# Seven expert matrices loaded during the last image's search, and the experts' second bias made a product

## The chip, the cores and the metric

The kernel runs on one core of one Trainium2 chip. The metric is device time in microseconds, the median of several executions. The time before is 3960.35 us, the median of 3 runs that lie between 3957.94 and 3962.71.

## The reference

Sixteen images of 256 x 256 numbers pass through a small vision tower. All numbers are 32-bit floats.

- A wavelet stage splits each image three times, weights the bands and puts it together again. From here an image is 256 tokens of 256 values.
- Layer 0: attention with 16 heads of 16 values, causal, and a feed-forward layer with 1024 hidden values (weights stored as integers with scales).
- Layer 1 attention: 16 heads of 64 values, with relative positions among keys and values. Each row of scores is cut to its largest 64 of 256, which takes a search, and the result is mixed over three orders.
- Layer 1 experts, cut to what matters here:

```python
vals_t, idx_t = jax.lax.top_k(probs.transpose(0, 2, 1), K)      # 8 tokens for each of 32 experts
merged = jnp.einsum('bked,bke->bed', tok, vals)                 # one row per image and expert
h = jnp.einsum('bei,eih->beh', jnp.concatenate([merged, ones], -1), w1)   # w1[e]: 257 x 1024
h = jax.nn.gelu(h, approximate=False)
o = jnp.einsum('bej,ejo->beo', jnp.concatenate([h, ones], -1), w2)        # w2[e]: 1025 x 256
out_tok = jnp.einsum('beo,bke->bkeo', o, vals)                  # scattered back onto the 8 tokens
```

The last row of each `w2[e]` is a bias, since its input is one. An expert's two matrices without bias rows are 1 MB each (1,048,576 bytes), so the 32 experts have 64 of them.

## The kernel before

The program has three parts, each a block with a barrier between.

**First block.** The wavelet stage works on four images at a time. SyncE meanwhile loads everything that later layers need, in the list `loads` (24 transfers), the weights of layer 0 (`wqk0`, `fc1`, `fc2`, ...) and of layer 1's attention (`wqk1`, `wv1`, ...) among them.

**Second block, the turns.** Images are pipelined over turns: `turn(nxt, now, old)` does layer 0 of image `nxt`, the attention search of image `now`, and the end of image `old`. A turn steps through the 16 heads (`h`). VectorE does the search: eight rounds of `MAX8` and `MATCH_REPLACE8` for each of two row tiles of a head. In the last turns there is no `nxt`: `turn(None, 15, 14)` searches the last image, and `turn(None, None, 15)` finishes it. The order on each engine is written out by hand. SyncE issues all transfers of the search on one queue. In every head it writes the probabilities to memory (`att_write`) and reads them back skewed (`att_read`, tile `band`); for each pair of heads it writes products with the relative positions (`rel_write`) and reads them back skewed (`rel_read`, tile `rel_in`), the writes in even heads, the reads in odd ones. A transfer's wait is made by SyncE ahead of it, so the queue stands while it waits.

**Third block, the experts.** SyncE loads `w1` and `w2` of each expert into one of `WBUFS = 4` slots. A slot is free when TensorE's product with its last content is done:

```python
for e in range(E1):
    if e >= WBUFS:
        sp.wait_ge(up_ps, e - WBUFS + 1)
    load_up(e)
    if e >= WBUFS:
        sp.wait_ge(down_ps, e - WBUFS + 1)
    load_down(e)
```

After the loads of expert 4 come four transfers that copy the gates (512 KB each) to four groups of 32 partitions, in memory of `wqk1`. TensorE's order is: turn the hidden rows of expert e - 1 (`turn_hidden`), the first product of e (`up`), the second product of e - 1 (`down`). The products work on four column groups of 32, so that one expert's outer sum lies in four quarters of the partitions. VectorE moves results (`take`, `bias_up`, `keep`), ScalarE does the GELU and issues the write of an expert's output to `expert_scr` on its own queue.

**The end.** SyncE loads the tokens (`tok`, four times 1 MB), waits until all outputs are written, and reads them back with the experts along the partitions (`o_all`, four transfers, one for each quarter; it lies over two slots of `w1`). GpSimd adds the rows `b2_rows` of bias to the first quarter, one instruction per image. TensorE then scatters: a product of `gates` and `o_all` per image and half, which sums over quarters and experts alike. VectorE adds the tokens, and SyncE writes an image out. Before the first image TensorE waits for the gates, all four reads and GpSimd's first addition.

## Time and profile before

| what | value |
|---|---|
| median of 3 runs | 3960.35 us |
| the profiled execution's own time | 3958.93 us |
| its span on the core | 3957.2 us |
| VectorE busy | 3506.5 us (89%) |
| TensorE products busy | 2931.4 us (74%) |
| ScalarE busy | 1883.9 us (48%) |
| GpSimd busy | 1619.1 us (41%) |
| moved by DMA | 396.18 MB, mean 100 GB/s |

An engine's share is its busy time over the span, an average over three blocks with different limits. Times inside the profile are counted from the span's start. The third block begins at 3713.1 us. In the rows, `w_all` holds the slots of `w1` and also `o_all`; `w` is a slot of `w2`, `wqk` holds the gates in the third block.

### The profile page before, as it was taken

How to read it: one execution, taken by the hardware profiler on the slowest of the kernel's cores; microseconds unless marked ns; L12 is line 12 of the kernel's file. 1: busy time of each engine (PE TensorE's matmuls, PEld its weight loads, DVE VectorE, ACT ScalarE, POOL GpSimd, SP SyncE). 2: the span in 40 equal slices, each digit the busy share in tenths (PEclk: the TensorE clock that was granted, in tenths of full speed). 3: DMA queues.
4: the chain of work that ended last, by engine and by line, in shares of the span. 5: the costliest groups of instructions: out<-in, count | busy, mean ns of one | idle time of the engine just before them, and what ended most of it. 6: DMA issues, size and time to landing. Idle time of an engine off the chain costs nothing. (4 is left out here: it accounts for less than half of the span.)

```text
span 3957.2 us, 65818 instructions
## 1 busy us (share of the span) xinstructions
PE 2931.4 (74%) x18040; PEld 1944.4 (49%) x18040; DVE 3506.5 (89%) x14527; ACT 1883.9 (48%) x5767; POOL 1619.1 (41%) x2758
## 2 busy tenths in 40 slices
PE   0367787878787878878787888787888878764465
PEld 0245555555555555555555555555555555542223
DVE  7519999999999999999999999999999999999112
ACT  0135555555645555555555555645555555543000
POOL 0123444444445454444444444445444444443101
PEclk9868988988897988888988888897888888887676
DMA  6002222222222222222222222222222222222599
GB/s 206 27 27 74 88 85 80 87 89 84 81 90 86 88 79 91 75 91 83 89 85 80 87 89 78 87 90 80 94 80 91 74 91 85 89 90 73 160 383 317
DMA packets 362023, 396.18 MB, mean 100 GB/s; under 512 B 88851, under 2 KB 350518, under 8 KB 359734
## 3 DMA queue, kind: packets, MB, share of 16 engines
q1 hardware_dynamic: 357046, 387.78, 30.3%
q10 hardware_dynamic: 4608, 4.20, 0.3%
q8 instruction: 145, 2.38, 0.2%
q14 instruction: 224, 1.84, 0.2%
HBM read 202.62 MB, written 189.27 MB: 99 GB/s over the span
## 5 line engine op out<-in xcount | busy, mean ns | idle before, releaser
L1550 DVE MAX8 top<-work 128x8 f32<-128x256 f32 x3584 | 1328.0, 412 | 0.0
L1558 DVE MATCH_REPLACE8 work<-top,work 128x256 f32<-128x256 f32 x3072 | 1232.3, 408 | 0.0
L835 POOL TENSOR_TENSOR scores<-scores,rel_in 128x512 f32<-128x512 f32 x256 | 325.5, 1293 | 563.2 <-ACT scores L1242 486.6
L848 POOL TENSOR_SCALAR probs<-probs,rsum 128x256 f32<-128x256 f32 x512 | 239.5, 480 | 582.1 <-DVE rsum L1576 550.5
L1377 ACT ACTIVATE probs<-scores,nmax 128x256 f32<-128x256 f32 x512 | 231.7, 501 | 376.6 <-POOL nmax L815 376.1
L1242 ACT ACTIVATE probsT<-bank 128x384 f32<-128x384 f32 (+1 forms) x512 | 277.1, 546 | 198.9 <-PE bank L962 118.4
L1172 PE MATMUL bank<-probsT,av 128*64 128x256 f32 x2048 | 289.9, 406 | 86.0 <-ACT av L1242 83.4
L840 POOL TENSOR_SCALAR probs<-probs,rsum 128x128 f32<-128x128 f32 (+1 forms) x512 | 222.0, 452 | 315.5 <-DVE rsum L1494 315.3
L1127 PE MATMUL bank<-xnT,wqk 128*128 128x256 f32 x1024 | 320.7, 469 | 30.5 <-ACT xnT L1242 30.5
L1568 DVE SCALAR_TENSOR_TENSOR probs<-scores,top,probs 128x256 f32<-128x256 f32 x512 | 286.5, 596 | 23.1 <-DVE top L1550 1.4
L1127 PEld LDWEIGHTS bank<-xnT,wqk 128*128 128x128 f32 x1024 | 235.8, 241 | 80.3 <-issue 35.7
L1139 PE MATMUL bank<-ident,probs 128*128 128x128 f32 x1024 | 180.9, 305 | 125.8 <-POOL probs L848 84.8
L1251 ACT ACTIVATE probs<-probs,nmax 128x128 f32<-128x128 f32 (+1 forms) x512 | 233.2, 473 | 69.7 <-DVE nmax L1486 69.6
L962 PE MATMUL bank<-ident,probs 128*128 128x128 f32 x768 | 164.6, 333 | 131.3 <-ACT yT L1291 123.3
L824 POOL TENSOR_TENSOR lowT<-probsT,upper 128x256 f32<-128x256 f32 (+1 forms) x256 | 148.2, 600 | 239.0 <-ACT probsT L1242 239.0
L1558 DVE MATCH_VALUE_LOAD work<-top,work 128x8 f32 x3072 | 234.5, 76 | 0.0
L1172 PEld LDWEIGHTS bank<-probsT,av 128*64 128x64 f32 x2048 | 128.0, 140 | 204.6 <-ACT av L1242 124.8
L1139 PEld LDWEIGHTS bank<-ident,probs 128*128 128x128 f32 x1024 | 136.7, 157 | 180.4 <-POOL probs L848 93.0
L1547 DVE MAX8 top<-scores 128x8 f32<-128x256 f32 x512 | 191.7, 416 | 37.8 <-SPq L747 37.3
L1154 PE MATMUL bank<-ident,band 128*128 128x128 f32 x512 | 101.8, 334 | 161.0 <-issue 128.7
L1558 DVE MATCH_REPLACE8 work<-top,scores 128x256 f32<-128x256 f32 x512 | 205.5, 409 | 0.0
L1242 ACT ACTIVATE scores<-bank 128x512 f32<-128x512 f32 x256 | 139.0, 597 | 136.7 <-PE bank L1108 136.7
(207 smaller groups left out, 6718.8 us busy)
## 6 DMA issues: line engine op xcount, KB each, us to landing
rel_scr<-rel_sb SPq DMA_DIRECT2D x256, 383.0 KB, 2.5
rel_in<-rel_scr SPq DMA_DIRECT2D x256, 256.0 KB, 3.2
att_scr<-probs SPq DMA_DIRECT2D x256, 256.0 KB, 2.2
w_all<-in_w SPq DMA_DIRECT2D x32, 1024.0 KB, 14.3
w<-in_w SPq DMA_DIRECT2D x32, 1024.0 KB, 12.7
band<-att_scr SPq DMA_DIRECT2D x256, 127.0 KB, 2.4
img<-in_x SPq DMA_DIRECT2D x4, 1024.0 KB, 5.0
h_tok<-img SPq DMA_DIRECT2D x4, 1024.0 KB, 3.9
```

The costliest lines, as they stand in the source:

```text
L835: pool.tensor_tensor(s, s, flat(rel_in[:, f % 2]), ALU.add).then_inc(s1_ready, 1)
L840: ins = pool.tensor_scalar(e, e, rsum0[:, t, h:h + 1], 1.0, ALU.mult, ALU.mult)
L848: ins = pool.tensor_scalar(probs1[:, h % SLOTS, t, :], probs1[:, h % SLOTS, t, :], rsum1[:, h % 2, t:t + 1], 1.0, ALU.mult, ALU.mult)
L1127: ins = pe.matmul(bank[2][:, i * T:(i + 1) * T], wqk1[:, c, at:at + P], src[:, c, :], start=(c == 0), stop=(c == NC - 1))
L1139: ins = pe.transpose(bank[4][:, kc * T + t * P:kc * T + (t + 1) * P], probs1[:, x % SLOTS, t, kc * P:(kc + 1) * P], ident[:, :])
L1172: ins = pe.matmul(outs[i], v, probsT1[:, i, kc, :], start=(kc == 0), stop=(k > 0 and kc == NT - 1))
L1242: act.activation(dst, src, ACT.Copy, **kw).then_inc(done, 1)
L1251: ins = act.activation(e, e, ACT.Exp, bias=nmax0[:, h % SLOTS0, t:t + 1], scale=-1.0, accum_out=sum0[:, t, h:h + 1])
L1377: ins = act.activation(probs1[:, h % SLOTS, t, :], scores[:, h % SLOTS, t, :], ACT.Exp, bias=nmax1[:, h % 2, t:t + 1])
L1550: last[t] = ch.step(dve.max(top[:, h % 2, t, r, :], src))
L1558: last[t] = ch.step(dve.match_replace(work[:, t, :], top[:, h % 2, t, r, :], src, NEG))
L1568: ins = dve.scalar_tensor_tensor(out=probs1[:, h % SLOTS, t, :], in0=scores[:, h % SLOTS, t, :], scalar=top[:, h % 2, t, ROUNDS - 1, 7:8], ...
```

## The change

It has four parts.

- `WBUFS` becomes 5, and seven of the ten slots get other places: slots of `w1` in `fc1`, `wqk0` and two thirds of a tile `spare`; slots of `w2` in `fc2`, `wv1` and the last third of `spare`. `spare` (24 KB per partition) also holds what were tiles of their own: `img` and `junk` of the first block, `big`, `v0`, `probs0` and `probsT0` of the turns. All of these, and `fc1`, `fc2`, `wqk0`, `wv1`, are last used before the last image's search, `big` at its beginning (`v1_moved`).
- In `turn(None, 15, 14)` SyncE issues the first seven matrices (`EARLY = 7`: both of experts 0 to 2, and `w1` of expert 3), one at the end of each odd head from 1 to 13. The third block starts with `w2` of expert 3. The gates now follow the loads of expert 5.
- `b2_rows` is loaded in the first block. TensorE adds the bias in `down`: one more product, which takes row e of the identity, repeated over 32 columns, times `b2_rows`, into the first quarter. GpSimd's additions and the wait for them go.
- `o_all` is a tile of its own, so SyncE does not wait for the last first product before the reads.

```diff
@@ -55,7 +55,9 @@
 
 E1, HID, K1 = 32, 1024, 8
 NH = HID // P
-WBUFS = 4
+WBUFS = 5
+EARLY = 7
+SPARE = 3 * NH * C
 GRP = 32
 QUARTERS = P // GRP
 BLOCKS = NH // QUARTERS
@@ -151,6 +153,31 @@
         xn2 = sb("xn2", [P, NT, C])
         xnT = sb("xnT", [P, NC, T])
         merged = sb("merged", [P, NC, E1, GRP])
+        b2_rows = sb("b2_rows", [E1, C])
+        spare = sb("spare", [P, SPARE])
+
+
+        def as_w1(x):
+            return x.rearrange("p (c n) -> p c n", c=NC)
+
+        def as_w2(x):
+            return x.rearrange("p (c n) -> p c n", c=NH)
+
+        def third(i):
+            return spare[:, i * NH * C:(i + 1) * NH * C]
+
+        w1 = [fc1[:, :, :], wqk0[:, :, :], as_w1(third(0)), as_w1(third(1))]
+        w2 = [fc2[:, :, :], as_w2(flat(wv1)), as_w2(third(2))]
+        w1_loaded = [sem(f"w1_loaded{i}") for i in range(WBUFS)]
+        w2_loaded = [sem(f"w2_loaded{i}") for i in range(WBUFS)]
+
+        def load_up(sp, e):
+            sp.dma_start(w1[e % WBUFS], A["w1"][e, 0:C, :].rearrange("(c p) n -> p c n", p=P))\
+                .then_inc(w1_loaded[e % WBUFS], 16)
+
+        def load_down(sp, e):
+            sp.dma_start(w2[e % WBUFS], A["w2"][e, 0:HID, :].rearrange("(c p) n -> p c n", p=P))\
+                .then_inc(w2_loaded[e % WBUFS], 16)
 
         s_load = sem("weights_loaded")
         s_const = sem("consts_ready")
@@ -184,6 +211,7 @@
             (gate[:, :, :], A["gate_w"].rearrange("(c p) n -> p c n", p=P)),
             (gate_b[:, :], A["gate_b"].rearrange("(a n) -> a n", n=1)),
             (b1_all[:, :, :], A["b1"]),
+            (b2_rows[:, :], A["w2"][:, HID, :]),
         ]
 
         with ExitStack() as stage:
@@ -198,12 +226,12 @@
             wdet = [None] + [ssb(f"wdet{j}", [P, 3, 3 * BR * C >> 2 * j]) for j in (1, 2, 3)]
             wapp = ssb("wapp", [P, BR * C >> 6])
             dbias = ssb("dbias", [P, 10])
-            img = ssb("img", [P, 2, BR, C])
+            img = spare[:, 0:2 * BR * C].rearrange("p (a k c) -> p a k c", a=2, k=BR)
             lo = ssb("lo", [P, BR * C // 2])
             hi = ssb("hi", [P, BR * C // 2])
             app = [None] + [ssb(f"app{j}", [P, BR * C >> 2 * j]) for j in (1, 2, 3)]
             det = [None] + [ssb(f"det{j}", [P, 3, BR * C >> 2 * j]) for j in (1, 2, 3)]
-            junk = ssb("junk", [P, 3 * BR * C // 4])
+            junk = spare[:, 2 * BR * C:3 * BR * C]
             dots = ssb("dots", [P, 10])
             logit = ssb("logit", [P, 10])
             top3 = ssb("top3", [P, 3])
@@ -622,15 +650,19 @@
                 return stage.enter_context(nc.sbuf_tensor(name, shape, dt))
 
 
-            big = ssb("big", [P, NF, T])
+            big = third(0).rearrange("p (f n) -> p f n", f=NF)
             qkT0, hid = big, big
             v1_next = big[:, :, :].rearrange("p (t a) n -> p t (a n)", t=NT)
-            v0 = ssb("v0", [P, NT, H0, SLOT])
+            at = NF * T
+            v0 = spare[:, at:at + NT * H0 * SLOT].rearrange("p (t h x) -> p t h x", t=NT, h=H0)
+            at += NT * H0 * SLOT
             nmax0 = ssb("nmax0", [P, SLOTS0, NT])
             sum0 = ssb("sum0", [P, NT, H0])
             rsum0 = ssb("rsum0", [P, NT, H0])
-            probs0 = ssb("probs0", [P, SLOTS0, 3 * P])
-            probsT0 = ssb("probsT0", [P, 2, 3 * P])
+            probs0 = spare[:, at:at + SLOTS0 * 3 * P].rearrange("p (h n) -> p h n", h=SLOTS0)
+            at += SLOTS0 * 3 * P
+            probsT0 = spare[:, at:at + 6 * P].rearrange("p (h n) -> p h n", h=2)
+            assert at + 6 * P <= SPARE
             yT0 = ssb("yT0", [P, NC, T])
             qkT1 = ssb("qkT1", [P, 2, 2, T])
             v1 = ssb("v1", [P, NT, INNER])
@@ -729,6 +761,23 @@
                             sp.wait_ge(g_ready, 1)
                             sp.dma_start(gates_scr[:, bass.ds(old, 1), :].rearrange("e b t -> e (b t)"),
                                          g_cur[:, :]).then_inc(end_saved, 16)
+                        if nxt is None and now is not None and h % 2 and h // 2 < EARLY:
+
+                            if h == 1:
+                                load_up(sp, 0)
+                            if h == 3:
+                                load_down(sp, 0)
+                            if h == 5:
+                                load_up(sp, 1)
+                            if h == 7:
+                                load_down(sp, 1)
+                            if h == 9:
+                                sp.wait_ge(v1_moved, 1)
+                                load_up(sp, 2)
+                            if h == 11:
+                                load_down(sp, 2)
+                            if h == 13:
+                                load_up(sp, 3)
                         if nxt is not None and h == NORM3 // 4:
                             sp.wait_ge(cur_done, 1)
                             sp.dma_start(rows(h_mid, nxt), cur[:, :, :]).then_inc(cur_saved, 16)
@@ -1597,23 +1646,20 @@
             def ssb(name, shape, dt=F32):
                 return stage.enter_context(nc.sbuf_tensor(name, shape, dt))
 
-            w1_all = ssb("w1_all", [P, WBUFS, NC, HID])
-            w1 = [w1_all[:, j] for j in range(WBUFS)]
-            w2 = [ssb(f"w2_{i}", [P, NH, C]) for i in range(WBUFS)]
+            w2.append(ssb("w2_3", [P, NH, C])[:, :, :])
+            w1.append(ssb("w1_4", [P, NC, HID])[:, :, :])
+            w2.append(ssb("w2_4", [P, NH, C])[:, :, :])
+            o_all = ssb("o_all", [P, B, C])
             hid = ssb("hid_q", [P, 2, HID // QUARTERS])
             act_in = ssb("act_in", [P, 2, BLOCKS, QUARTERS, B])
             act_out = ssb("act_out", [P, 2, BLOCKS, QUARTERS, GRP])
             out_rows = ssb("out_rows", [P, 2, C])
             tok = ssb("tok", [P, B, NT, C])
-            b2_rows = ssb("b2_rows", [E1, C])
-
-
-            o_all = w1_all[:, 0:2].rearrange("p w c n -> p (w c n)").rearrange("p (b c) -> p b c", b=B)
+
+
             gates = wqk1[:, :, :].rearrange("p c n -> p (c n)").rearrange("p (b t) -> p b t", b=B)
 
             gates_loaded = sem("gates_loaded")
-            w1_loaded = [sem(f"w1_loaded{i}") for i in range(WBUFS)]
-            w2_loaded = [sem(f"w2_loaded{i}") for i in range(WBUFS)]
             padded = sem("expert_pads_cleared")
             up_ps = sem("expert_hidden_in_psum")
             hid_ready = sem("expert_hidden_rows_ready")
@@ -1624,7 +1670,6 @@
             out_kept = sem("expert_out_kept")
             out_written = [sem(f"expert_out_written{i}") for i in range(2)]
             out_read = [sem(f"expert_out_read{q}") for q in range(QUARTERS)]
-            out_biased = sem("expert_out_biased")
             tok_loaded = [sem(f"tokens_loaded{i}") for i in range(4)]
             sc_ps = sem("scattered_in_psum")
             sum_ready = sem("tokens_ready")
@@ -1636,31 +1681,22 @@
 
             @block.sync
             def _(sp):
-                def load_up(e):
-                    sp.dma_start(w1[e % WBUFS], A["w1"][e, 0:C, :].rearrange("(c p) n -> p c n", p=P))\
-                        .then_inc(w1_loaded[e % WBUFS], 16)
-
-                def load_down(e):
-                    sp.dma_start(w2[e % WBUFS][:, :, :], A["w2"][e, 0:HID, :].rearrange("(c p) n -> p c n", p=P))\
-                        .then_inc(w2_loaded[e % WBUFS], 16)
-
-                for e in range(E1):
+                for e in range(EARLY // 2, E1):
                     if e >= WBUFS:
                         sp.wait_ge(up_ps, e - WBUFS + 1)
-                    load_up(e)
+                    if 2 * e >= EARLY:
+                        load_up(sp, e)
                     if e >= WBUFS:
                         sp.wait_ge(down_ps, e - WBUFS + 1)
-                    load_down(e)
+                    load_down(sp, e)
                     if e == WBUFS:
 
                         for q in range(QUARTERS):
                             sp.dma_start(gates[GRP * q:GRP * (q + 1), :, :], gates_scr).then_inc(gates_loaded, 16)
-                        sp.dma_start(b2_rows[:, :], A["w2"][:, HID, :]).then_inc(gates_loaded, 16)
                 for i in range(4):
                     sp.dma_start(tok[:, PER * i:PER * (i + 1), :, :], h_att[i * PER * T:(i + 1) * PER * T, :].rearrange(
                         "(b t p) c -> p b t c", p=P, t=NT)).then_inc(tok_loaded[i], 16)
 
-                sp.wait_ge(up_ps, E1)
                 for i in range(2):
                     sp.wait_ge(out_written[i], 16 * (E1 // 2))
                 for q in range(QUARTERS):
@@ -1674,11 +1710,6 @@
             @block.gpsimd
             def _(pool):
                 pool.memset(act_out[:, :, :, :, :], 0.0).then_inc(padded, 1)
-                pool.wait_ge(gates_loaded, 16 * (QUARTERS + 1))
-                pool.wait_ge(out_read[0], 16)
-                for b in range(B):
-                    pool.tensor_tensor(o_all[0:E1, b, :], o_all[0:E1, b, :], b2_rows[:, :], ALU.add)\
-                        .then_inc(out_biased, 1)
 
             @block.tensor
             def _(pe):
@@ -1711,7 +1742,10 @@
                         for q in range(QUARTERS):
                             ins = pe.matmul(bank[4 + e % 2][GRP * q:GRP * (q + 1), 0:C], act_out[:, e % 2, i, q, :],
                                             w2[e % WBUFS][:, q * BLOCKS + i, :],
-                                            start=(i == 0), stop=(i == BLOCKS - 1))
+                                            start=(i == 0), stop=(i == BLOCKS - 1 and q > 0))
+
+                    ins = pe.matmul(bank[4 + e % 2][0:GRP, 0:C], ident[0:E1, e:e + 1].to_broadcast([E1, GRP]),
+                                    b2_rows[:, :], start=False, stop=True)
                     ins.then_inc(down_ps, 1)
 
                 for e in range(E1 + 1):
@@ -1721,11 +1755,10 @@
                         up(e)
                     if e >= 1:
                         down(e - 1)
-                pe.wait_ge(gates_loaded, 16 * (QUARTERS + 1))
+                pe.wait_ge(gates_loaded, 16 * QUARTERS)
                 for q in range(QUARTERS):
                     pe.wait_ge(out_read[q], 16)
                 for b in range(B):
-                    pe.wait_ge(out_biased, b + 1)
                     if b == 0:
 
                         pe.wait_ge(biased, E1)
```

The order of SyncE's queue in the search shows where an early load stands. This is the beginning of the last image's search before, heads 0 and 1 (`att_scr<-probs` is `att_write`, `band` is `att_read`):

```order
L698 DMA att_scr<-probs 128x2x256 [waits probs1_normalised]
L690 DMA rel_in<-rel_scr 128x2x256 [waits rel_written0]
L690 DMA rel_in<-rel_scr 128x2x256 [waits rel_written1]
L706 DMA band<-att_scr 128x2x127 [waits att_written0]
L698 DMA att_scr<-probs 128x2x256 [waits att_read1,probs1_normalised]
L706 DMA band<-att_scr 128x2x127 [waits att_written1]
L682 DMA rel_scr<-rel_sb 128x2x383 [waits rel_read0,rel_ready]
```

And the same place of the change:

```order
L730 DMA att_scr<-probs 128x2x256 [waits probs1_normalised]
L722 DMA rel_in<-rel_scr 128x2x256 [waits rel_written0]
L722 DMA rel_in<-rel_scr 128x2x256 [waits rel_written1]
L738 DMA band<-att_scr 128x2x127 [waits att_written0]
L175 DMA fc<-in_w 128x2x1024
L730 DMA att_scr<-probs 128x2x256 [waits att_read1,probs1_normalised]
L738 DMA band<-att_scr 128x2x127 [waits att_written1]
L714 DMA rel_scr<-rel_sb 128x2x383 [waits rel_read0,rel_ready]
```

The first matrix (expert 0's `w1`, into `fc1`) stands behind the band read of head 1 and ahead of the write of head 2. Six more stand so, at every second head.

The start of the third block on SyncE's queue, in the change (`w_3`, `w_4`, `fc`, `wqk`, `wv` are slots of `w1` or `w2`; `wqk<-gates_scr` are the gates):

```order
L1682 UNCONDITIONAL_BRANCH [waits barrier_Pool_Activation_PE_DVE_SP_release]
L179 DMA w_3<-in_w 128x8x256
L175 DMA w_4<-in_w 128x2x1024
L179 DMA w_4<-in_w 128x8x256
L175 DMA fc<-in_w 128x2x1024 [waits expert_hidden_in_psum]
L179 DMA fc<-in_w 128x8x256 [waits expert_out_in_psum]
L1695 DMA wqk<-gates_scr 32x4096 x4
L175 DMA wqk<-in_w 128x2x1024 [waits expert_hidden_in_psum]
```

Before, eight matrices stood ahead of the first load with a wait; now three do.

The end of TensorE's order before, the last two experts and the scatter (`merged` is the input of a first product, `act_out` of a second, `ident,hid_q` the turning):

```order
L1691 MATMUL bank<-w_all,merged 32x256 x8
L1712 MATMUL bank<-w_2,act_out 32x256 x8
L1701 MATMUL bank<-ident,hid_q 128x128 x2
L1712 MATMUL bank<-w_3,act_out 32x256 x8
L1735 MATMUL bank<-w_all,wqk 128x256 x32
```

And in the change:

```order
L1722 MATMUL bank<-wqk,merged 32x256 x8
L1743 MATMUL bank<-fc,act_out 32x256 x8
L1747 MATMUL bank<-b_rows,ident 32x256
L1732 MATMUL bank<-ident,hid_q 128x128 x2
L1743 MATMUL bank<-wv,act_out 32x256 x8
L1747 MATMUL bank<-b_rows,ident 32x256
L1768 MATMUL bank<-o_all,wqk 128x256 x32
```

A product with `b_rows` now stands behind every second product of an expert. The profile counts each product of 32-bit floats as two instructions.

## Rows read from the trace of the kernel before

**Rows 1.** The page: mean DMA busy share in tenths, 40 slices of the span

```profile
DMA  6002222222222222222222222222222222222599
```

**Rows 2.** Stretches: busy PE, PEld, DVE, ACT, POOL; TensorE clock, DMA share, GB/s

```profile
40.00:50.00 10.00, 0.00 (x0) 0.00 (x0) 9.62 (x29) 0.00 (x0) 0.00 (x0) 1.00 1.04 384
3487.00:3489.00 2.00, 2.00 (x9) 1.71 (x8) 2.00 (x8) 1.07 (x2) 1.63 (x2) 0.56 0.03 8
3760.00:3900.00 140.00, 87.86 (x832) 36.75 (x836) 26.45 (x72) 7.42 (x24) 0.00 (x0) 0.68 1.06 383
```

**Rows 3.** The chain that ended last, expert stage and end: start, us, what

```profile
3861.13 50.53 DMA w_all<-in_w x4
...
3931.27 3.43 POOL w_all L1680 x5
...
3936.99 16.90 PE bank L1735 x64
```

**Rows 4.** Groups of instructions by line, from 3713 us on

```profile
L1691 PE MATMUL bank<-w_all,merged 128*32 128x256 f32 x512 | 53.3, 556 | 87.0 <-DMA w_all<-in_w 87.0
```

**Rows 5.** Timeline of TensorE and SyncE in the steady stretch

```profile
3863.85 1.94 PE L1691 MATMUL bank<-w_all,merged 128*32 128x256 f32 x16 [1.36 <-DMA w_all<-in_w]
3865.56 1.93 PE L1712 MATMUL bank<-w,act_out 128*32 128x256 f32 x16
3867.42 0.52 PE L1701 MATMUL bank<-ident,hid_q 128*128 128x128 f32 x2
3869.78 1.07 PE L1691 MATMUL bank<-w_all,merged 128*32 128x256 f32 x16 [1.84 <-DMA w_all<-in_w]
3870.66 1.05 PE L1712 MATMUL bank<-w,act_out 128*32 128x256 f32 x16
...
3887.07 1.07 PE L1691 MATMUL bank<-w_all,merged 128*32 128x256 f32 x16 [1.83 <-DMA w_all<-in_w]
...
3894.85 6.98 SPq L1640 DMA_DIRECT2D w_all<-in_w  x1
```

**Rows 6.** SyncE's waits from 3640 us, and the page's DMA row of `w1`

```profile
SPq L1640 <- PE bank L1691: 93.5, 20, 6.9
...
w_all<-in_w SPq DMA_DIRECT2D x32, 1024.0 KB, 14.3
```

**Rows 7.** Timeline of SyncE and GpSimd in head 1; the third block's start

```profile
3482.72 1.89 POOL L913 COPY v<-big 128x2048 f32<-128x2048 f32 x1
...
3484.85 0.36 SPq L706 DMA_DIRECT2D band<-att_scr  x1
...
3494.58 0.36 SPq L698 DMA_DIRECT2D att_scr<-probs  x1
...
3713.09 0.38 SPq L1640 DMA_DIRECT2D w_all<-in_w  x1
...
3719.83 1.94 PE L1691 MATMUL bank<-w_all,merged 128*32 128x256 f32 x16 [8.00 <-DMA w_all<-in_w]
```

**Rows 8.** Timeline of TensorE in the output projection of the last image

```profile
3688.52 2.48 PE L1062 MATMUL bank<-wo,mixT 128*128 128x256 f32 x7
...
3690.93 0.29 PEld L1064 LDWEIGHTS bank<-bo,ones 1*128 1x128 f32 x2 [0.33 <-issue]
...
3691.55 0.51 PEld L1062 LDWEIGHTS bank<-wo,mixT 128*128 128x128 f32 x3 [0.33 <-issue]
```

**Rows 9.** The end: timeline, the four reads, additions, DMA by stretch

```profile
3911.70 1.70 PE L1691 MATMUL bank<-w_all,merged 128*32 128x256 f32 x16 [2.18 <-DMA w_all<-in_w]
...
L1667 SPq DMA_DIRECT2D w_all<-expert_scr x4: 319/422/423, 3923.3 to 3924.5; - x4
...
DMA to landing us min/median/max: 7.9/10.7/12.1
...
3935.00:3936.00 1.00, 0.00 (x0) 0.00 (x0) 0.00 (x0) 0.00 (x0) 1.00 (x2) 0.50 0.04 16
3936.00:3937.00 1.00, 0.01 (x1) 0.04 (x1) 0.00 (x0) 0.00 (x0) 1.00 (x3) 0.50 0.00 0
```

## The prediction

> **What bounds the kernel now.** The page comes first. Its 40 slices show DMA at two tenths through the sixteen images and then two last slices at nine tenths and more [rows 1]. So the kernel is two kernels: about 3600 us of search, where VectorE is busy nearly all the time, and an end of some 244 us in which DMA is the busy resource. The change moves work from the second into the first, so the second is read closely.
>
> The stretch table gives its rate: over 140 us of the expert stage the DMA share is 1.06 at 383 GB/s, while TensorE is busy 88 of 140 us [rows 2]. The chain of waits agrees: its long pieces there are landings of first expert matrices (50.53 us for four in a row) [rows 3]. In the list of groups TensorE's first product sat idle 87.0 us before w1 landings, 2.7 us for each of 32 experts [rows 4]. The timeline shows one expert: up products start at 3869.78 and, three experts later, at 3887.07, 5.76 us each. An expert moves 2 x 1.049 MB of weights and 0.131 MB of output, 2.228 MB, and 2.228 / 5.76 = 387 GB/s, the rate of the stretch [rows 5].
>
> A contrary reading stands in the waits of SyncE: 93.5 us on the up product, 20 times, as if buffers were short [rows 6]. But the load of expert 31 is held 6.98 us, to 3901.8, while the product that it needs, that of expert 27, began at 3887.07 and was done by 3888.2 [rows 5, 6]. What held it was the full queue. I take bandwidth as the bound, not four buffers.
>
> **The change, part by part.** Only differences are costed; times are against the profiled execution, 3958.93 us (span 3957.2), which lies 1.4 us under the median of 3960.35.
>
> 1. *Seven matrices leave the stage.* 7 x 1.0486 MB = 7.34 MB, at 383 GB/s [rows 2] = 19.2 us. Their experts' outputs still have to be written, so the weights alone count. At the rate of the three experts, 387, it would be 19.0. Both stages begin their own loads at once when the last barrier falls, so the stream starts at the same place and is 7.34 MB shorter. The gates' slow transfer lies inside it before and after. **-19.2 us.** The Trainium skill (SBUF — State Buffer, the table of peaks behind "Door 1") gives some 358 GB/s between HBM and one core. By that the seven would be an estimated 20.5 us and the sum -19.4; this trace's 383 GB/s is above it, so the measurement decides.
>
> 2. *The same seven in the search.* Each is issued by SyncE at an odd head, right behind the band read. In one such head that read is issued at 3484.85, and the queue's next issue is the probabilities' write at 3494.58, 9.7 us later [rows 7]. DMA moved no more than 8 GB/s from 3487 to 3489 [rows 2]. A megabyte needs 2.7 us of the full rate, so it ends near 3490. The relative scores' read of the same head is issued ahead of it. The engine that sets the time there, VectorE, can hardly be touched by the transfer itself: from 40 to 50 us, with DMA at 1.04 and 384 GB/s, it was busy 9.62 of 10 us [rows 2]. The wait on the values' copy at head 9 is for something done in head 1, at 3484.6 [rows 7], so nothing queues behind it. I take **0**, with bounds 0 and +2.7 us (seven issues of 0.38 us, as the one at 3713.09 [rows 7], if all were exposed).
>
> 3. *Five buffers for four.* By the reading above the queue is full with four: **0**. If it were the buffers, see the rivals.
>
> 4. *The bias rows' load* moves to the first loads, behind 24 others that nobody needs until much later; in the stage 32 KB go: **-0.1 us** (0.033 MB at 383 GB/s).
>
> 5. *The bias as a product.* One more f32 product per expert, 32 rows by 256 columns into one quarter of the columns. The trace of before has none like it, so it is bounded. The 8 up products fill four column groups two deep, so two in a row last from one start to the next engine step: 1.71 us at the lower clock (3863.85 to 3865.56), 0.88 us at the higher (3869.78 to 3870.66) [rows 5]. One is thus 0.86 or 0.44 us. The nearest in kind is the output projection's bias, one row by 256 columns, 0.62 us from its start to the next product's [rows 8]. Thirty of them fall into the 2.7 us of waiting per expert [rows 4]. That cover holds: the worst cycle is 1.71 + 1.86 + about 0.6 + 0.86 = 5.0 us against 5.76 [rows 5]. Two lie on the path at the end, the one of expert 30 before the last turn and the one of expert 31: 2 x 0.62 = **+1.2 us**, bounds 0 (the reads that follow still find other transfers in the queue) and 1.7. The Trainium skill (TensorEngine Tiling (Array Packing), Key Properties) says that changing the tiling mode drains TensorE. That speaks against a product of 32 rows between products of 128. The trace, where the projection changes from 128 rows to one, shows the new product starting at 3690.93, while the one before is modelled to end at 3691.00 [rows 8]: no drain to be seen. Were each change to cost a gap of 0.3 us as in the load row there, three on the path would give +0.9, and the sum -17.2.
>
> 6. *GpSimd's additions go.* The chain of waits blames them: additions from 3931.27, then TensorE at 3936.99 [rows 3]. Here the list must not be trusted. TensorE's first product needs only the first addition, over 0.7 us after it began (3.43 us for five) [rows 3], and all four reads of the outputs. The reads took 7.9 to 12.1 us; the fourth was issued at 3924.5, so 12.1 us puts it at 3936.6 [rows 9]. DMA still moved 16 GB/s in 3935 to 3936, and 0 after [rows 9]. The last read held TensorE, and later additions (0.7 each) run ahead of the products, 16.90 / 16 = 1.06 us per image [rows 3]. **0**, bound 5.0 us as a rival. What is late next is the read itself, unchanged.
>
> The tail from w1 of expert 31 (up product at 3911.70) to the end, 45.5 us, thus moves earlier as a block [rows 9]. Sum: -19.2 + 0 + 0 - 0.1 + 1.2 + 0 = **-18.1 us**. Against its own time 3940.8; carried to the median, 3960.35 - 18.1 = **3942.2 us**, 0.46% less. A measurement of this kernel can tell about 0.2% (7.9 us) from no change.
>
> **Rivals.**
>
> *A. GpSimd did hold TensorE.* For it: the chain [rows 3]. Against it: the rows on the reads [rows 9]. Then the reads were in by about 3931.9 and the scatter starts 5.0 us sooner: 3942.2 - 5.0 = 3937.2.
>
> *B. TensorE becomes the bound.* The product in one column group may cost more than I bound, or stall on its row mode. To bind, TensorE needs over 5.76 us per expert, 0.8 above the 5.0 of the lower clock. With 6.0 us, the last up product starts 31 x 6.0 = 186 us after the stage's barrier (3713.1), at 3899.1, where DMA alone would allow 3911.7 - 19.3 = 3892.4: +6.7, 3948.9. Against it: 88 of 140 us busy, and a clock that was partly high, 0.68 [rows 2].
>
> *C. The change does not do what it says,* because the rhythm of 5.76 us comes from buffers and not from bytes. Then the early matrices spare only the first landing: the first up product came at 3719.83, and SyncE's first load at 3713.09 [rows 7], 6.7 us. That gives 3960.35 - 6.7 + 1.1 = 3954.7, within 0.2%. For it: the 93.5 us. Against it: the full share, and the held load.
>
> *D. Slower: the search pays.* The place is SyncE's queue at odd heads. If a matrix of the search lands as slowly as in the stage, 14.3 us [rows 6], it is 14.3 - 9.7 = 4.6 us in front of the next head's write and, behind that, the relative scores' transfers, and VectorE waits. Seven times 4.6 is 32 us: 3942.2 + 32 = 3974. It decides from 18.1 / 7 = 2.6 us per matrix. Against it: a landing in the stage is long by what is queued ahead, and here the queue is empty within 3 us.
>
> **How the numbers follow.** Forecast 0.77; A 0.08; B 0.06; C 0.06; D 0.03. The forecast's own range is 3938 to 3947: the loads by 0.5, the bias down to 0 or up to 1.7, the search up to 2.7, and runs that differ by 2.4 us either way, which will not all add up. The range reaches to A at its lower and B at its upper end: 3935 to 3949. Left out are C, D and the edges. Faster by over 0.2% (below 3952.4): forecast, A and B, 0.91; within: C, 0.06; slower: D, 0.03.
>
> **What would show it.** In the profile after: seven w loads in the last search, each landing in under 6 us, and the search as long as before (barrier within 1 us of 3713). The first up product within 1 us of the stage's start. About 383 GB/s and 5.8 us per expert in the middle, up product 31 near 3892.5. One more product per expert of 0.4 to 0.9 us, and TensorE waiting on w1 for that much less per expert. At the end the scatter's first product right behind the last read, some 25 us after the last up product, as now 25.3 (3911.70 to 3936.99), plus 1. I am wrong if that distance shrinks by 4 or more (A), if the experts' rhythm changes (B, C), or if the stage starts later (D).

## The result and the profile after

The changed kernel takes 3934.1 us, the median of 6 runs (3931.25 to 3939.26). The kernel before, run beside it, took 3957.73 us in 6 runs (3953.37 to 3962.71). The ratio is 0.9941, with a 95% interval of 0.9928 to 0.9954. That is 23.6 us less, where 18.1 were predicted, and the median lies 0.9 us below the lower end of the range. The profiled execution took 3931.99 us (span 3930.2). One execution of the kernel before beside e5 to e8, of 6512.81 us, was in a slow state and is left out below.

The page of the kernel after, mean DMA busy share and GB/s in 40 slices; its first line answers to [rows 1]:

```profile
DMA  6002222222222222222222222232322222234399
GB/s 208 27 19 82 89 75 90 89 85 82 85 94 76 91 85 86 77 89 86 81 88 89 79 87 91 80 94 77 94 72 94 85 85 78 88 117 135 93 383 323
```

The two slices with 117 and 135 GB/s are the last image's search, which now carries the seven matrices. In stretches (columns as in [rows 2]) the search and the middle of the expert stage read:

```profile
3470.00:3665.00 195.00, 107.42 (x662) 67.92 (x662) 187.92 (x776) 70.41 (x211) 69.11 (x116) 0.79 0.38 120
3760.00:3880.00 120.00, 90.43 (x760) 34.65 (x756) 23.23 (x63) 6.49 (x21) 0.00 (x0) 0.68 1.06 390
```

The second row is the first surprise. The DMA share is 1.06 as before, but it stands for **390 GB/s** and not for 383 [rows 2] (384 in the same 120 us). The steps from one expert's first product to the next agree: the last 20 take 5.73 us each, before 5.86 (5.79 without one step of 7.2 us near the end).

SyncE's queue in head 1 of that search, and TensorE and SyncE at the third block's start, answer to [rows 7]:

```profile
3480.28 0.36 SPq L738 DMA_DIRECT2D band<-att_scr  x1
3480.68 0.47 SPq L175 DMA_DIRECT2D fc<-in_w  x1
3490.05 0.36 SPq L730 DMA_DIRECT2D att_scr<-probs  x1
...
3709.79 0.38 SPq L179 DMA_DIRECT2D w<-in_w  x1
3709.83 1.94 PE L1722 MATMUL bank<-fc,merged 128*32 128x256 f32 x16 [1.30 <-PEq L648]
```

An early load costs SyncE 0.47 us, and the queue then stands until 3490.05 anyway. The first product of the stage starts 0.04 us behind the stage's first load, where it used to come 6.7 us behind it.

TensorE over three of the last experts answers to [rows 5]:

```profile
3867.41 1.45 PE L1722 MATMUL bank<-spare,merged 128*32 128x256 f32 x16 [1.49 <-DMA spare<-in_w]
3868.61 1.96 PE L1743 MATMUL bank<-spare,act_out 128*32 128x256 f32 x16
3870.49 1.03 PE L1747 MATMUL bank<-b_rows,ident 32*32 32x256 f32 x2
3871.46 0.44 PE L1732 MATMUL bank<-ident,hid_q 128*128 128x128 f32 x2
3873.13 1.07 PE L1722 MATMUL bank<-w,merged 128*32 128x256 f32 x16 [1.23 <-DMA w<-in_w]
3874.01 1.05 PE L1743 MATMUL bank<-w,act_out 128*32 128x256 f32 x16
3874.99 0.61 PE L1747 MATMUL bank<-b_rows,ident 32*32 32x256 f32 x2
3875.53 0.44 PE L1732 MATMUL bank<-ident,hid_q 128*128 128x128 f32 x2
3878.86 1.93 PE L1722 MATMUL bank<-fc,merged 128*32 128x256 f32 x16 [2.89 <-DMA fc<-in_w]
```

The bias product (L1747) takes 0.97 us from its start to the next one's at the lower clock (3870.49 to 3871.46), 0.54 us at the higher (3874.99 to 3875.53). In the steady stretch TensorE still waits for a `w1` ahead of every first product, so it is not the bound there.

The chain that ended last, from the last expert's first product to the scatter (columns as in [rows 3]), and the four reads, which answer to [rows 9]:

```profile
3884.38 1.36 PE bank L1722 x16
3885.74 1.71 PE bank L1743 x16
3887.45 0.99 PE bank L1747 x2
3888.44 0.40 PE bank L1732 x2
...
3889.55 1.07 PE bank L1743 x16
3890.62 0.56 PE bank L1747 x2
...
3891.65 5.32 DMA expert_scr<-out_rows
...
3898.34 11.48 DMA o_all<-expert_scr
3909.82 0.24 issue
3910.06 16.87 PE bank L1768 x64
```

The scatter starts at 3910.06, behind the last read, and no addition stands between.

**Where the time went.** Four sections of the span tell it. The *stage* runs from the third block's first load to the last expert's first product, *C* from there to the scatter's first product, *D* from there to the end. All in us, from one profile each:

| kernel | block starts | stage | C | D | span |
|---|---|---|---|---|---|
| before | 3713.1 | 198.6 | 25.3 | 20.2 | 3957.2 |
| after | 3709.8 | 174.6 | 25.7 | 20.1 | 3930.2 |
| difference | -3.3 | -24.0 | +0.4 | -0.1 | -27.0 |

The stage became 24.0 us shorter; the seven loads had been costed at 19.2. So the question is what the other 5 us are, and whether the 3.3 us ahead of the block belong to the change.

### The profile page after: what moved, and what is told of

Read it like the earlier page. It is cut to its first block and busy times, and to the rows that moved or that the text cites. A ratio compares the mean times of both kernels' runs of the same rounds, so it can differ in the third digit from the quotient of the medians.

```text
span 3930.2 us, 65917 instructions
## 1 busy us (share of the span) xinstructions
PE 2934.2 (75%) x18104; PEld 1940.6 (49%) x18104; DVE 3502.3 (89%) x14527; ACT 1881.4 (48%) x5767; POOL 1602.8 (41%) x2742
## 5 line engine op out<-in xcount | busy, mean ns | idle before, releaser
L889 POOL TENSOR_SCALAR spare<-spare,rsum 128x128 f32<-128x128 f32 (+1 forms) x512 | 221.5, 450 | 316.6 <-DVE rsum L1543 316.6
L1188 PE MATMUL bank<-ident,probs 128*128 128x128 f32 x1024 | 181.4, 306 | 133.0 <-POOL probs L897 91.5
L1300 ACT ACTIVATE spare<-spare,nmax 128x128 f32<-128x128 f32 (+1 forms) x512 | 233.0, 473 | 75.4 <-DVE nmax L1535 75.3
L1011 PE MATMUL bank<-ident,spare 128*128 128x128 f32 x768 | 165.2, 334 | 134.6 <-ACT yT L1340 126.6
L1011 PEld LDWEIGHTS bank<-ident,spare 128*128 128x128 f32 x768 | 101.5, 167 | 192.9 <-issue 177.0
```

Of the source, the lines that this page charges most:

```text
L889: ins = pool.tensor_scalar(e, e, rsum0[:, t, h:h + 1], 1.0, ALU.mult, ALU.mult)
L1011: ins = pe.transpose(bank[0][:, i * P:(i + 1) * P], probs0[:, h % SLOTS0, i * P:(i + 1) * P], ident[:, :])
L1188: ins = pe.transpose(bank[4][:, kc * T + t * P:kc * T + (t + 1) * P], probs1[:, x % SLOTS, t, kc * P:(kc + 1) * P], ident[:, :])
L1300: ins = act.activation(e, e, ACT.Exp, bias=nmax0[:, h % SLOTS0, t:t + 1], scale=-1.0, accum_out=sum0[:, t, h:h + 1])
```

## The experiments

Two theories stood after the result. **Bytes:** the seven loads are worth their 19 us, and something else in the stage adds 5. **Rhythm:** the buffers set it (rival C), so the fifth slot gives what is missing. Parts of the change were therefore undone one at a time. The stage is read from one profile for each kernel. How far such readings wander shows in e8 below, whose edit lies behind the stage: its stage took 176.2 us and the change's 174.6, and two profiles of the kernel before gave 198.6 and 197.9. A difference of under 2 us between two stages therefore says nothing. The kernel before ran beside each group: 3957.2 us in 19 runs (e1 to e4), 3956.8 in 8 (e5 to e8), 3957.65 in 9 (e9 to e12).

### e1 and e2: none and three of the matrices early

```diff
-EARLY = 7
+EARLY = 0
```

This is e1; e2 has 3 in that place.

> The changed kernel with none of the seven matrices loaded early; five slots and the bias product stay. Stage here means third block's start to the start of the last first product: 198.6 us before, 174.6 after. If bytes bound the stage, all seven come back at 2.7 us each: stage 193 to 195 us, time 19 us above the changed kernel. If the rhythm comes from buffers (rival C), only the first landing comes back: stage about 181 us, time 7 us above. What is left between this kernel and the one before (about 4 to 5 us if bytes) belongs to the fifth slot, the gates' place or the measurement.

> The changed kernel with three matrices loaded early in place of seven. Bytes: four matrices of 2.74 us come back, stage 185 to 186 us, time 11 us above the changed kernel. Rival C: the first expert is there at the start either way, so stage within 1 us of 174.6.

e1: 3954.55 us, ratio 0.9994 (0.9984 to 1.0004), stage 193.9 us, which is **19.3 us** above the change. e2: 3945.63 us, 0.9973 (0.9963 to 0.9983), stage 186.45, 11.9 above for four matrices, where 7 / 4 of that would be 20.8. The time goes with the bytes, if not evenly: the first three matrices give 7.5 us (2.5 each), the other four 11.9 (3.0 each). Rival C, under which the loads give 6.7 us in all, is refuted. But e1 loads nothing early and still has a stage 4.7 us shorter than before, so the missing part is not in the early loads. The medians show less of it: e1 is 2.7 us under the kernel before, and its interval includes no difference at all.

### e3: four slots for five

```diff
-WBUFS = 5
+WBUFS = 4
...
-            w1.append(ssb("w1_4", [P, NC, HID])[:, :, :])
-            w2.append(ssb("w2_4", [P, NH, C])[:, :, :])
```

> The changed kernel with four slots in place of five, gates still behind expert 5's loads, seven matrices still early. If the fifth slot gave the steady stretch its faster step (5.83 us per expert before, 5.72 after), the step is 5.8 again and the stage 2 to 4 us longer, 177 to 179 us. If the slots count for nothing, as predicted, stage within 0.7 us of 174.6 and the extra gain lies in the gates' place or in the measurement.

3937.87 us, ratio 0.995 (0.9938 to 0.9963). The stage is 177.7 us, 3.15 above the change (1.5 above e8's), but its last 20 steps take 5.71 us each: the fifth slot does not set the steady rate. SyncE's queue at the stage's start shows what it does:

```profile
3712.13 0.37 SPq L179 DMA_DIRECT2D w<-in_w  x1
3714.15 0.37 SPq L175 DMA_DIRECT2D fc<-in_w  x1
3720.34 0.37 SPq L179 DMA_DIRECT2D fc<-in_w  x1
3720.76 0.58 SPq L175 DMA_DIRECT2D wqk<-in_w  x1
3724.63 0.37 SPq L179 DMA_DIRECT2D wv<-in_w  x1
```

With seven of eight slots filled ahead, only one load is free to go. Each other one waits for a product, and the transfers run out; in stretches of the same kernel:

```profile
3719.50:3722.00 2.50, 2.50 (x16) 0.89 (x18) 0.72 (x2) 0.31 (x1) 0.00 (x0) 0.50 0.38 82
3722.00:3724.50 2.50, 2.50 (x26) 0.88 (x18) 0.42 (x1) 0.00 (x0) 0.00 (x0) 0.71 0.85 285
```

The DMA share falls to 0.38 there. A slot more keeps three loads free at the start. How many microseconds that is worth is less sure than the dip, since the stage's excess is not much more than the wander.

### e4: the additions back on GpSimd

```diff
+                pool.wait_ge(out_read[0], 16)
+                for b in range(B):
+                    pool.tensor_tensor(o_all[0:E1, b, :], o_all[0:E1, b, :], b2_rows[:, :], ALU.add)\
+                        .then_inc(out_biased, 1)
...
-                    ins = pe.matmul(bank[4 + e % 2][0:GRP, 0:C], ident[0:E1, e:e + 1].to_broadcast([E1, GRP]),
-                                    b2_rows[:, :], start=False, stop=True)
...
+                    pe.wait_ge(out_biased, b + 1)
```

> The changed kernel with the bias product taken out and GpSimd's sixteen additions and their wait put back. My reading: the last read held TensorE, not GpSimd, so from the last first product to the scatter it is 24.5 to 25.7 us (25.3 before, 25.7 after), and the time within 1 us of the changed kernel. Rival A (GpSimd held TensorE): the same distance grows by 4 to 5 us, to 30.

3935.41 us, ratio 0.9946 (0.9933 to 0.9959), within the interval of the change. GpSimd and TensorE at the scatter:

```profile
3907.40 8.20 POOL L1717 TENSOR_TENSOR o_all<-o_all,b_rows 32x256 f32<-32x256 f32 x12
3912.74 2.21 PEld L1772 LDWEIGHTS bank<-o_all,wqk 128*128 128x128 f32 x6 [21.02 <-issue]
3912.78 2.47 PE L1772 MATMUL bank<-o_all,wqk 128*128 128x256 f32 x5 [20.57 <-DMA o_all<-expert_scr]
```

The first row counts the twelve additions that reach into the stretch asked for; the first of all sixteen started at 3906.72. So GpSimd had been adding for 6.1 us, and TensorE waited for the last read, not for it. Rival A (5.0 us from GpSimd) is refuted. C is 26.2 us, against 25.7 with the bias products, which tells nothing of their price: C lay between 25.3 and 26.8 us in the eight profiles with them, and between 25.3 and 26.2 in the six without. Without the bias products the reads are issued 11.5 us behind the last first product and the scatter follows 14.7 us later, with them it is 12.7 and 13.0. In this pair the reads give back what TensorE delays; that the token loads have meanwhile left the queue would explain it, but is not shown.

### e5 and e6: the kernel before again, and it with the new places alone

e5 has no edit. e6 is the kernel before with the slots where the change has them, with four of each kind, nothing early, the gates and the additions as before. As in the change, the bias rows are loaded in the first block and SyncE does not wait for the last first product before the reads. Its core:

```diff
+        w1 = [fc1[:, :, :], wqk0[:, :, :], as_w1(third(0)), as_w1(third(1))]
+        w2 = [fc2[:, :, :], as_w2(flat(wv1)), as_w2(third(2))]
...
-            w1_all = ssb("w1_all", [P, WBUFS, NC, HID])
-            w1 = [w1_all[:, j] for j in range(WBUFS)]
-            w2 = [ssb(f"w2_{i}", [P, NH, C]) for i in range(WBUFS)]
+            w2.append(ssb("w2_3", [P, NH, C])[:, :, :])
+            o_all = ssb("o_all", [P, B, C])
```

> The kernel before, unchanged, profiled once more. In the stretch from 3780 to 3870 us its first profile moved 383 GB/s, and all five profiles of changed kernels 388 to 392, with four slots too. If the rate belongs to the run or the chip, this profile shows 388 to 392 GB/s and a stage 2 to 3 us under 198.6. If it belongs to the kernel, it shows 382 to 385 and 198 to 199 us.

> The kernel before but for where things lie: three slots of w1 and w2 each in finished layers' memory and in the shared tile, a tile of its own for the outputs, the bias rows loaded early; four slots, nothing early, GpSimd's additions, gates behind expert 4. If places make the rate, 388 to 392 GB/s and a stage near 196 us, with the kernel before on the same chip at 383. If not, the same rate and stage as the kernel before on the same chip, within 1 us.

In the stretch from 3780 to 3870 e5 moves 384 GB/s, its stage takes 197.9 us and the block starts at 3709.6. So the rate belongs to the kernel, while the 3.3 us ahead of the block do not: they are gone in a second profile of the kernel before. e6 in the same stretch:

```profile
3780.00:3870.00 90.00, 54.90 (x536) 23.05 (x528) 17.42 (x48) 4.95 (x16) 0.00 (x0) 0.72 1.06 389
```

389 GB/s, and a stage of **193.5 us**: 4.4 to 5.1 us below the two profiles of before. One execution of each (3956.71 us for e6, 3954.14 for e5) shows no gain in time: e6's block started at 3716.6, 6.9 us later than e5's. The stage does separate them, and it is as short as e1's, which has a fifth slot as well. So where nothing is early the fifth slot gives nothing that shows (193.9 and 193.5), and the difference in the stage is in the places. It rests on the stages and rates of single profiles; the rates agree, with 383 or 384 GB/s in before, e5 and e9, and 388 to 391 in every kernel with the new places.

### e9 and e10: what about the places

Before, `w1_all` begins at byte 109,440 of each partition, and all eight slots stand one behind the other, each 8,192 bytes long. In the change six of the ten still follow one another so, from byte 110,464 on, but the other four (from 20,128, 34,560, 42,752 and 68,384) stand off that spacing (though the second and third of them are again 8,192 apart). e6 has four slots in the even row and four off it. e9 shifts all of them by 1 KB and keeps the distances; e10 puts 544 bytes ahead of six of the eight slots (`w1`'s 2 and 3, and `w2`'s four), the other two staying beside each other.

```diff
+            ssb("gap", [P, 256])
             w1_all = ssb("w1_all", [P, WBUFS, NC, HID])
```

```diff
-            w1_all = ssb("w1_all", [P, WBUFS, NC, HID])
...
+            w1_all = ssb("w1_all", [P, 2, NC, HID])
...
+            for i in range(6):
+                ssb(f"gap{i}", [P, 136])
```

> The kernel before with an unused 1 KB ahead of the experts' tiles, so all eight slots lie 1 KB higher, at 110,464 plus multiples of 8,192 bytes, where the changed kernel's shared tile begins. Moving three slots of each kind gave 389 GB/s for 384 and a stage 4.4 us shorter. If the slots' distance from a 4 KB line makes the difference, this one shows 388 or more between 3780 and 3870 us and a last step of 5.8 us. If it is their even spacing or their region, it stays at 383 to 385 GB/s with a step of 5.79 us and a stage near 198.

> The kernel before with 544 unused bytes ahead of each of six slots, so that no two of the six stand a multiple of 8,192 bytes apart; the region is the same. If even spacing (all slots at one address modulo 8 KB while transfers into several are under way) slows them, 388 GB/s or more, and a stage near 194. If the region or the distance from a 4 KB line does, 383 to 385 GB/s and near 198.

The stretch from 3780 to 3870 of e9:

```profile
3780.00:3870.00 90.00, 56.14 (x536) 23.67 (x538) 17.17 (x48) 4.95 (x16) 0.00 (x0) 0.69 1.07 383
```

and of e10:

```profile
3780.00:3870.00 90.00, 56.62 (x536) 23.41 (x528) 17.48 (x48) 4.95 (x16) 0.00 (x0) 0.68 1.06 389
```

The shift alone does nothing (383 GB/s, stage 198.4), which is a miss for the idea that the start address mattered. Breaking the even spacing restores 389 GB/s, and the stage falls to 195.0 us, 2.9 to 3.6 under the two profiles of before. That fits the rate: the 71.3 MB of 32 experts (2.228 each) are 186.2 us at 383 GB/s and 183.3 at 389. The remaining 1.4 us between e10 and e6 are within the wander; 0.8 of them are one long step at the end. One of the last two steps takes 6.7 us in e10 and 7.2, 6.8 and 7.4 in before, e5 and e9, but none of them over 5.9 in e6 and the change. Its cause stays open. So does why an even spacing is slower; the runs show that it is, in three profiles against one with the gaps, and only this pattern of gaps was tried.

### e7 and e8: the slow transfers on other queues

The gates, and the reads of the outputs, go to 32 partitions each, and in the change the reads moved at 229 GB/s, at a full share:

```profile
3903.00:3907.00 4.00, 0.00 (x0) 0.00 (x0) 0.00 (x0) 0.00 (x0) 0.00 (x0) 0.50 1.06 229
```

e7 issues the gates on ScalarE's queue at the block's start, e8 two of the four reads there.

```diff
-                        for q in range(QUARTERS):
-                            sp.dma_start(gates[GRP * q:GRP * (q + 1), :, :], gates_scr).then_inc(gates_loaded, 16)
...
+                for q in range(QUARTERS):
+                    act.dma_start(gates[GRP * q:GRP * (q + 1), :, :], gates_scr).then_inc(gates_loaded, 16)
                 act.wait_ge(padded, 1)
```

```diff
-                for q in range(QUARTERS):
+                for q in range(QUARTERS // 2):
...
+                for q in range(QUARTERS // 2, QUARTERS):
+                    act.dma_start(o_all[GRP * q:GRP * (q + 1), :, :], expert_scr[:, GRP * q:GRP * q + B, :])\
+                        .then_inc(out_read[q], 16)
```

> The changed kernel with the gates' four transfers issued by ScalarE on its own queue at the third block's start, not by SyncE behind expert 5's loads. On SyncE's queue these 2.1 MB run alone at some 230 GB/s for 10 to 12 us, which costs 4 to 5 us against the full rate. If they are slow only because nothing else runs beside them, other transfers fill in and the stage is 3 to 5 us shorter, 170 to 172 us. If they hold the engines whatever runs beside them, the stage stays within 1 us of 174.6.

> The changed kernel with the four reads of the outputs split: quarters 0 and 1 by SyncE, 2 and 3 by ScalarE, both behind the last write. If a read is slow because it fills only 32 partitions, two quarters of different halves run side by side, the last read lands 3 to 5 us earlier, and from the last first product to the scatter it is 21 to 23 us in place of 25.7. If the rate of 200 to 250 GB/s is that of such reads in any order, 25 to 26 us.

Neither gained what was hoped for. e7: 3935.47 us, 0.9948 (0.9935 to 0.9961), stage 176.0. The gates are as slow beside the experts' loads as among them, where the change moved 236 GB/s from 3728 to 3733 us and 263 from 3733 to 3738. All of DMA in e7, while the gates are under way:

```profile
3713.00:3718.00 5.00, 4.27 (x37) 1.33 (x33) 1.14 (x3) 1.59 (x2) 0.00 (x0) 0.50 0.81 190
3718.00:3723.00 5.00, 5.00 (x40) 1.84 (x36) 0.72 (x2) 0.31 (x1) 0.00 (x0) 0.50 1.12 255
3723.00:3728.00 5.00, 5.00 (x59) 1.96 (x48) 1.51 (x4) 0.31 (x1) 0.00 (x0) 0.92 0.95 181
```

e8: 3934.89 us, 0.9944 (0.993 to 0.9958), C 25.9. The four reads together:

```profile
3903.00:3907.00 4.00, 0.00 (x0) 0.00 (x0) 0.00 (x0) 0.00 (x0) 0.00 (x0) 0.50 0.99 246
```

The rate hardly moves. The Trainium skill (SBUF — State Buffer, "Door 1: The DMA port swizzle") says that 32 partitions reach 8 of 16 ports, which for large transfers tends to some 218 GB/s. The 229 here lie 5% above it, but this is no clean test, since the four reads fill both halves of the partitions and are under way together. The Trainium skill (DMA: Bandwidth & Descriptors, Rules for kernel authors) also advises against two transfers into disjoint halves of the partitions, since both use all 16 DMA engines; with 246 GB/s for reads into two halves from two queues, the trace agrees.

### e11 and e12: the slow transfer early, then nine matrices

If a slow transfer cannot be made fast it can be moved. In the last turn, `turn(None, None, 15)`, DMA is nearly idle, and the gates of images 0 to 14 exist. e11 loads them there; the stage only adds image 15.

```diff
+                        if nxt is None and now is None and h == 1:
+                            for q in range(QUARTERS):
+                                sp.dma_start(gates[GRP * q:GRP * (q + 1), 0:B - 1, :], gates_scr[:, 0:B - 1, :])\
+                                    .then_inc(gates_loaded, 16)
...
```

e12 is e11 with two more matrices ahead of these gates, in memory shared with `rel_sb`, `rel_in` and `scores`:

```diff
+                            load_down(sp, 3)
+                            load_up(sp, 4)
```

> The changed kernel with the gates of images 0 to 14 loaded in the last turn, where DMA is idle, behind the band's last read; the third block loads only image 15's. 1.97 MB that run at 230 GB/s leave the stage, so by the theory that DMA bounds it, the stage is 8 to 9 us shorter (165.5 to 167) and the time near 3926. If the queue runs dry where the gates were, or the last turn is delayed by them, 3 to 5 us are left.

> As e11, and two more matrices (w2 of expert 3 and w1 of expert 4) loaded in the last turn into memory of the search's scores and relative products, which are done. 2.1 MB at 385 GB/s more leave the stage: 5.4 us, stage 160 to 162 us and time near 3920, some 14 us under the changed kernel. If four and a half experts in hand let the queue run dry while TensorE catches up (as it did with four slots, e3), 2 to 3 us of it are lost.

e11: **3927.47 us**, ratio 0.9925 (0.9912 to 0.9939). The stage is 166.2 us, 8.4 shorter than the change's, and the block starts no later (3709.5). The gates in their new place:

```profile
3665.00:3670.00 5.00, 2.32 (x10) 1.57 (x12) 0.00 (x0) 0.60 (x1) 0.99 (x2) 0.50 0.94 216
3670.00:3675.00 5.00, 3.96 (x30) 2.07 (x26) 0.00 (x0) 0.86 (x2) 0.00 (x0) 0.69 0.94 197
```

e12: **3923.85 us**, ratio 0.9917 (0.9904 to 0.9931), the lowest here, 33.8 us under the kernel before; its interval overlaps e11's, so the two are not told apart. Its stage fell by 2.0 us only, not by 5.4:

```profile
3715.00:3720.00 5.00, 5.00 (x40) 1.93 (x38) 1.33 (x4) 0.31 (x1) 0.00 (x0) 0.65 0.62 180
3720.00:3725.00 5.00, 4.90 (x70) 2.07 (x68) 1.94 (x6) 0.62 (x2) 0.00 (x0) 1.00 0.98 343
```

This is e3's hole again: with nine of ten slots filled, one load is free at the start, and the share falls to 0.62. For every matrix that is early, one free slot is missing when the stage begins.

## Why the prediction was off, point by point

- **What bounds the kernel: right.** Bandwidth sets the stage's rhythm, before and after: e1 and e2 give 19.3 us for seven matrices and 11.9 for four, and five slots instead of four move neither rate nor step. That the experts' rhythm would change had been named as a sign of being wrong, by rival B or C. It did change, by what the step from 383 to 390 GB/s makes of it, but for neither reason.
- **Point 1, the loads, -19.2 us: right.** e1 against the change gives 19.3. That it agrees to 0.1 us is luck: single stages wander by up to 1.6, and e2 splits it unevenly.
- **Point 2, the search, 0: right as far as the runs can tell.** The seven landed in 5.4 to 8.2 us, not each in under 6 as forecast, which cost nothing that shows. The block's start lay between 3707.4 and 3716.6 us over 14 profiles. With nothing early it was 3709.4 to 3716.6, with early loads 3707.4 to 3712.4. Rival D, 32 us later, did not come. The profile pair's -3.3 us is this wander.
- **What failed: the sum had no term for the places of the slots.** "Seven of the ten slots get other places" stood in the change, but the working took the stage's 383 GB/s as the rate of DMA and kept it for the kernel after. It is the rate of eight evenly spaced slots; with the new places it is 389 to 390. e6 has its worth in the stage, 5.1 us against the profile used and 4.4 against e5, and no rival covered it.
- **Point 3, five buffers for four, 0: half right.** On its own the slot gives nothing (e6, e1). But it was costed in the state of before, where eight loads stand free at the start. With seven early it carries up to 3.15 us (e3): the loads with four slots would have given 193.5 - 177.7 = 15.8 us, and not 19.2. In the sum this was hidden, since both came together.
- **Point 4, the bias rows' load:** too small to be seen.
- **Point 5, the bias product, +1.2 us: mis-sized, inside its bounds.** On the path the two products take 0.99 and 0.56 us, but C grew by 0.4 only, which is less than C wanders. The low bound's reason, that the reads still find other transfers in the queue, fits e4, which without them issues its reads 1.2 us sooner and starts the scatter 0.5 us later; it is not shown by itself. The product that follows starts before the modelled end of the bias product (3875.53 against 3875.60). The Trainium skill (TensorEngine Tiling (Array Packing), Key Properties) says that a change of tiling mode drains TensorE; no gap of its own is to be seen here, but from one start to the next it is 0.54 and 0.97 us, where point 5 estimated 0.44 and 0.86, and a drain could be in that 0.1.
- **Point 6, GpSimd, 0: right**, shown by e4. The chain of waits named the wrong engine, as the prediction said.
- **The base.** The kernel before took 3957.7 us beside the change and not 3960.35. Of the 8.1 us between 3942.2 and 3934.1 this is 2.6. The other 5.5 are the places (4.4 to 5.1) and 0.8 us of the bias, which make 5.2 to 5.9; finer than that the runs do not tell. With the 23.6 us that were gained, a base of 3960.35 would have given 3936.7, inside the stated range. But that would have been luck, in the part of the range that was kept for rival A.

In all: -4.4 to -5.1 (places), -19.3 (loads, with the fifth slot), +0.4 (C) give -23.3 to -24.0 us, where the medians show -23.6.

## What to carry to other kernels

A rate read from a trace belongs to the layout that made it: when a change moves buffers, ask what rate the new places have, and probe it with a kernel that moves only them. When loads are taken out of a full stage, count what is left free to issue at its start, since each slot filled early is one that must wait for a product. A slow transfer at full DMA share costs its time wherever it stands in the stage, so put it where DMA is idle: the gates' move (8.4 us of the stage) paid more than two more matrices (2.0 us, hardly more than the wander). And before a few microseconds of a stage are explained, find out how far the same stage wanders from profile to profile.

## What the runs showed of the hardware

- **Destinations that all stand a multiple of 8,192 bytes apart were slower to fill.** Eight 1 MB slots one behind the other, 8,192 bytes of each partition long: 383, 384 and 383 GB/s (before, e5, e9). With 544 bytes ahead of six of them, or with half of them off the even row: 389 (e10, e6). The DMA share reads 1.06 or 1.07 in all, so the share does not show the loss; only GB/s does.
- **Transfers into 32 partitions ran at 197 to 246 GB/s at a share of 0.94 to 1.06**, on SyncE's queue (229, and 216 and 197 in e11) or on two queues (246, e8); loads into 128 partitions reached 390.
- **The block's start moves by up to 9 us between profiles**, two of the same kernel by 3.5 (3713.1, 3709.6), so a difference of a few us in the span of one profile says nothing until the sections of it are set apart. The sections wander too: the stage by 1.6 us (the change and e8), C from 25.3 to 26.8 us.
